# Second attention: value products moved ahead of a step's first scores

## The edit

In each step the value products stand first, ahead of the scores. The third and fourth turn stand behind the first and second unit; before, they stood ahead of the third unit and behind the value products. The lists of ScalarE (copies of the third and fourth turned weights) and VectorE (copy of the value products) and the counts that are waited for follow.

```diff
@@ -708,7 +708,7 @@
                     pe.wait_ge(maxed.sem, maxed.at(i, 4 * p + 2 * g - 2))
                     if g == 1:
 
-                        pe.wait_ge(out_ready.sem, out_ready.at(i, p - LAG_VALUE))
+                        pe.wait_ge(out_ready.sem, out_ready.at(i, p - LAG_VALUE + 1))
                     q = slice(b * S, (b + 1) * S)
                     for m, (qs, ks) in enumerate(((q_hi, k_hi), (q_hi, k_lo), (q_lo, k_hi))):
                         for e in range(2):
@@ -732,7 +732,7 @@
             def value(j, v, sched, first_one, i, p):
                 b = v // half
 
-                pe.wait_ge(maxed.sem, maxed.at(i, min(4 * p + 4, HEADS)))
+                pe.wait_ge(maxed.sem, maxed.at(i, min(4 * p, HEADS)))
                 if v % half == 0:
 
                     made_in = sched if b else full
@@ -758,16 +758,19 @@
                 for p in range(len(sched.slots)):
                     behind = lagging(p, LAG_VALUE, i)
                     lag = lagging(p, LAG_TURN, i)
+                    if behind:
+                        value(*behind, sched, first_one, i, p)
                     if p < STEPS:
                         score(i, p, sched, first_one, lag)
+                    elif lag:
+                        turn(*lag, 0)
+                        turn(*lag, 1)
                     units = units_of(sched, p)
                     for m in range(4):
-                        if behind and m == 3:
-                            value(*behind, sched, first_one, i, p)
-                        if lag and (m > 1 or p >= STEPS):
-                            turn(*lag, m)
                         for u, unit in units[m:m + 1] if m < 3 else units[m:]:
                             project(u, unit, sched, i)
+                        if lag and m < 2:
+                            turn(*lag, m + 2)
 
             def ahead(first, end):
                 for u in range(first, end):
@@ -853,12 +856,12 @@
                         if p < STEPS:
                             exp(i, 4 * p + m)
                         if lag and m == 3:
-                            keep_turned(*lag, 2)
+                            keep_turned(*lag, 3)
                         if m:
                             for args in units[m - 1:m]:
                                 take(*args, sched, i)
-                    if lag:
-                        keep_turned(*lag, 3)
+                        if lag and m == 1:
+                            keep_turned(*lag, 2)
                     for args in units[3:]:
                         take(*args, sched, i)
                     if isinstance(i, int) and i == 0 and p in (1, 3):
@@ -1014,6 +1017,9 @@
                 for p in range(len(sched.slots)):
                     units = units_of(sched, p)
                     g = 4 * p
+                    behind = lagging(p, LAG_VALUE, i)
+                    if behind:
+                        keep_group(*behind)
                     if p < STEPS:
                         for m in range(4):
                             find_max(i, g + m)
@@ -1028,10 +1034,7 @@
                     if j is not None:
                         router.add_z(dve, j)
                         router.moments(dve, router.averaged)
-                    behind = lagging(p, LAG_VALUE, i)
                     for m in range(4):
-                        if behind and m == 3:
-                            keep_group(*behind)
                         if p < STEPS:
                             norm(i, g + m)
                             if m < 3:
```

## The program it belongs to

```python
# _L1_xattn_ref, for every batch b and head h
Q = jnp.einsum('bqd,hdk->hbqk', q, w_qs)
K = jnp.einsum('bsd,hdk->hbsk', k, w_ks)
V = jnp.einsum('bsd,hdv->hbsv', v, w_vs)
scores = jnp.einsum('hbqk,hbsk->hbqs', Q, K) / scale
scores = jnp.where(attention_mask[None, :, :, :], -jnp.inf, scores)
attn = jax.nn.softmax(scores, axis=-1)
out = jnp.einsum('hbqs,hbsv->hbqv', attn, V)
cat = out.transpose(1, 2, 0, 3).reshape(b, qlen, h * vd)
lin = cat @ W_o.T + b_o
# then a residual, a normalisation with gamma and beta
```

## Where the time went without the edit

| What | before |
|---|---|
| median of 3 runs | 1465.75 us |
| lowest, highest | 1461.24, 1466.14 us |
| span of the profiled execution | 1489.2 us |
| own time of the profiled execution | not listed apart from the three runs |
| TensorE busy over the span | 1299.5 us, 87% |
| VectorE busy | 865.2 us, 58% |
| ScalarE busy | 821.1 us, 55% |
| scores of the second attention, first to last start | 650.6 to 1267.1 us |
| TensorE busy from 750 to 850 us | 98.45 of 100 us, granted clock 1.00 |

### One profiled run, no edit

How to read it: one execution, slowest core, us unless ns; L and a number is a source line. 1 busy time by engine, 2 the same in 40 slices (tenths; PEclk the granted TensorE clock), 3 DMA queues, 4 the chain that set the end, 5 groups by cost and what they waited for, 6 DMA issues and landing times. The chain is left out here.

```text
span 1489.2 us, 35357 instructions
## 1 busy us (share of the span) xinstructions
PE 1299.5 (87%) x10336; PEld 1012.5 (68%) x10336; DVE 865.2 (58%) x2869; ACT 821.1 (55%) x2242; POOL 448.6 (30%) x825
## 2 busy tenths in 40 slices
PE   5898889888449999979999999999999999459991
PEld 3666666666338888868777787878787877336661
DVE  4766566566335645687666767667666767322223
ACT  3887677777335655576555645565555655223332
POOL 6425554454312342530012121121312121322221
PEclk9999999999769999999999999999999999769996
DMA  7943133230043542410000000000000014312215
GB/s 223 365 133 112 54 112 101 68 112 12 12 136 131 198 141 105 122 37 24 12 13 23 11 12 11 14 20 12 23 11 23 0 40 171 125 39 62 64 61 146
DMA packets 45829, 115.03 MB, mean 77 GB/s; under 512 B 9048, under 2 KB 29208, under 8 KB 42044
## 3 DMA queue, kind: packets, MB, share of 16 engines
q1 hardware_dynamic: 38080, 97.26, 20.0%
q0 software_dynamic: 7168, 14.99, 3.1%
q10 hardware_dynamic: 480, 1.64, 0.4%
HBM read 70.42 MB, written 47.65 MB: 79 GB/s over the span
## 5 line engine op out<-in xcount | busy, mean ns | idle before, releaser
L844 ACT COPY b_prob_t<-b_ps_t 128x300 f32<-128x300 f32 x256 | 103.8, 406 | 150.7 <-PE b_ps_t L728 149.0
L836 ACT ACTIVATE b_prob<-b_prob,b_low 100x361 f32<-100x361 f32 x256 | 153.4, 600 | 20.0 <-DVE b_low L984 19.5
L1592 ACT ACTIVATE a_prob<-a_prob,a_low 100x361 f32<-100x361 f32 x256 | 153.3, 601 | 0.2 <-DVE a_low L1735 0.2
L660 PE MATMUL b_ps_p<-b_context_part,b_wk_part 128*128 128x362 f32 x768 | 150.1, 338 | 0.4 <-DVE b_keys_lo L915 0.4
L666 PE MATMUL b_ps_p<-b_wv_part,b_context_part 128*128 128x512 f32 (+1 forms) x576 | 149.7, 404 | 0.0
L1600 ACT COPY a_prob_t<-a_ps_t 128x300 f32<-128x300 f32 x256 | 97.5, 407 | 91.9 <-PE a_ps_t L1494 77.5
L984 DVE CUSTOM_DVE_ANT_0 b_prob<-b_ps_s,b_mask_bias 100x361 f32<-100x361 f32 x256 | 124.7, 531 | 38.3 <-PE b_ps_s L716 18.4
L1735 DVE CUSTOM_DVE_ANT_0 a_prob<-a_ps_s,a_mask_bias 100x361 f32<-100x361 f32 x256 | 121.4, 531 | 33.1 <-PE a_ps_s L1484 24.1
L728 PE MATMUL b_ps_t<-ident,b_prob 100*128 100x100 f32 x768 | 118.5, 263 | 12.8 <-ACT b_prob_t L844 9.7
L660 PEld LDWEIGHTS b_ps_p<-b_context_part,b_wk_part 128*128 128x128 f32 x768 | 125.3, 189 | 1.3 <-DVE b_keys_lo L915 0.7
L728 PEld LDWEIGHTS b_ps_t<-ident,b_prob 100*128 100x128 f32 x768 | 78.2, 142 | 59.4 <-issue 40.1
(11 more groups left out here) (307 smaller groups left out, 2641.9 us busy)
## 6 DMA issues: line engine op xcount, KB each, us to landing
rows_in<-zero SPq DMA_DIRECT2D x44, 514.0 KB, 6.1
w<-in_c_fc SPq DMA_DIRECT2D x8, 1024.0 KB, 7.0
w<-in_c_proj SPq DMA_DIRECT2D x8, 1024.0 KB, 5.7
a_context<-in_ctx SPq DMA_DIRECT2D x16, 361.0 KB, 3.6
b_context<-in_ctx SPq DMA_DIRECT2D x16, 361.0 KB
rows_in<-rows_in SPq DMA_DIRECT2D x8, 514.0 KB, 5.4
f_xe<-rows_in SPq DMA_DIRECT2D x8, 514.0 KB
f_xe<-rows_in SPq DMA_DIRECT2D x32, 128.5 KB
```

The source lines that it names most:

```text
L660: ins = nc.tensor.matmul(bank[:, 0:LN2], w_parts["k"][a][:, k, t * P:(t + 1) * P], cx_parts[s][b][:, k, :], start=m == 0, stop=m == DK * l ...
L836: nc.scalar.activation(prob[0:S, k, 0:L], prob[0:S, k, 0:L], ACT.Exp, bias=low[0:S, k:k + 1], scale=-1.0, accum_out=total[0:S, k:k + 1]).t ...
L1592: nc.scalar.activation(prob[0:S, k, 0:L], prob[0:S, k, 0:L], ACT.Exp, bias=low[0:S, k:k + 1], scale=-1.0, accum_out=total[0:S, h:h + 1]).t ...
```

## On the chip

Slower: a run takes 0.52% more time than it did.

| What | before | after |
|---|---|---|
| median | 1463.49 us (4 runs) | 1470.39 us (4 runs) |
| lowest, highest | 1459.85, 1466.14 us | 1469.13, 1472.38 us |
| ratio after to before, 95% interval | | 1.0052, 1.0032 to 1.0071 |
| time of the profiled execution, its span | | 1470.09 us, 1468.2 us |
| first scores to last scores of the second attention | 650.6 to 1267.1 us: 616.5 us | 622.5 to 1247.8 us: 625.3 us |

The account below looks back on a forecast made before the run. TensorE was taken to set the pace in the second attention. Turn joins gain 6.5 us, other turn waits 1.5 us, VectorE's late copy loses 5 us: a gain of 3 us, 1463 us, range 1453 to 1475 us in 8 cases of 10.

Parts of the forecast that it names:

- TensorE sets the pace: Second attention: TensorE is the bound; its waits total 14.4 us, under 1% of the kernel, so reordering cannot gain more from waits.
- A turn between projections: Fourth turn's new place, about 60 steps: 0.21 us against 0.32 us behind the value products, 6 to 7 us gained.
- Step 0 comes out even: Each step 0: the fourth turn's 0.86 us wait goes, the second scores wait about 0.9 us for VectorE's copy.
- The 3.17 us: Step 0: how late VectorE was said to come back to work, its copy of the value products then coming first.
- VectorE's late copy of the value products: Steps after an output projection and after the routing: 0.3 us in two steps of eight, 16 in all, 5 us lost.
- the other turn waits: TensorE's waits in front of turns, apart from the fourth turn's at step 0: some 1.5 us of them go.
- the sum: Whole kernel: 6.5 + 1.5 - 5, a gain of 3 us, giving 1463 us.
- The strongest way to a slower kernel: VectorE late in most steps: 0.3 us in all 60 costs 18 us, 1476 us; slower by over 0.5% had chance 0.24.

## Review

### Why the prediction was wrong

The prediction was 1463 us, a gain of 3 us on the 1465.75 us known then; the kernel took 1470.39 us, 6.9 us more than the 1463.49 us of before. The time lay inside the range (1453 to 1475 us); the direction was wrong.

**The main cause.** Before, the value products and the fourth turn (the transposition of the fourth head's softmax weights), about 1.5 us of TensorE work (1.19 and 0.31 us from start to start), stood ahead of the fourth unit of each step. They filled the time in which VectorE and ScalarE, one step's softmax behind, free what TensorE needs next. With the values at the step's start that filling is gone from the middle. In step 4, where VectorE does a residual and its moments ahead of its copies, TensorE's projection of queries waited 0.73 us for its PSUM bank in every pair. VectorE starts the copy that frees this bank as early as before, 6.4 us behind the step's first scores; it is TensorE that comes to the bank earlier. Step 4 grew from 10.19 to 11.02 us. In steps 5 to 7 the fourth turn stood one short unit behind the third and waited for ScalarE's copy of it, 0.39 us in step 7. With the value products alone put back, step 4 took 10.22 us and its queries didn't wait. With them at the start and the fourth turn a unit later in steps 5 to 7 the kernel took 1467.95 us, and with VectorE's copy in step 4 put ahead of the residual besides (the repaired kernel below), 1463.09 us, level with the kernel before at 1463.27 us. So taking these two waits away is worth as much as the loss. Which of the two is larger stays open: 4.9 us by the medians for the one in step 4 and 2.4 us for the turn's, 3.9 and 4.0 us in the traces.

The looped pair's 1.13 us divide as follows, us a pair, each kind of work counted from its start to the next start less the idle time shown:

| | before | after |
|---|---|---|
| idle time shown in front of TensorE's work | 0.93 | 2.38 |
| turns | 9.75 | 9.36 |
| projections of queries, with the waits that no idle entry shows | 5.10 | 5.42 |
| all the rest | 64.87 | 64.62 |

Point by point:

- *TensorE sets the pace and waits for only 14.4 us in the stage, so reordering can gain little from waits.* Right. It also meant that any new wait is a loss, which the prediction didn't follow up: the waits in front of the turns, scores and value products, with the new one in front of the queries, were 23.2 us after the change.
- *A turn between projections costs 0.11 us less than one behind the value products; 6 to 7 us in all.* The sign was right and the size about double. The two instances compared stood ahead of different projections. Sorted by what follows, a turn behind the values held TensorE 0.25 us ahead of keys and 0.31 us ahead of queries; one between units held it 0.20 and 0.26 us. That is 0.05 us a turn, 3 us in 60 steps, and agrees with the 0.39 us a pair of the table. The values cost 1.19 us ahead of scores as ahead of a turn, as assumed. Steps 1 and 2, with hardly a new wait, gained 0.06 and 0.13 us.
- *Step 0 comes out even: a wait of 0.86 us goes, one of 0.9 us comes.* It gained 0.41 us. The first wait went. The second, of the second scores for VectorE's copy, was 0.2 us at most and came in two pairs of six, since VectorE was back 1.9 to 2.6 us after its last work there. The 3.17 us that the prediction took as its lateness are the idle time in front of it; the scores had been ready for 1.9 us of them. A wait that the prediction didn't have came too: the value products at the head of step 1 waited 0.28 us a pair for ScalarE's copy.
- *VectorE's late copy of the value products costs 0.3 us in two steps of eight.* The steps were right, 3 and 7; the waits were 0.51 and 0.17 us, 0.68 us a pair against 0.6.
- *1.5 us of the other turn waits go.* Failed: outside step 0 of the looped pairs the turns waited 6.5 us before and 6.6 us after. In six pairs 2.3 us of waits for ScalarE came in step 7, where the turns had not waited before, and took the place of those that went.
- **The step that failed** is the sum's list of new waits. It held only the copy that the diff's changed count names, and took the place that the value products left for free. The waits for a projection bank in step 4 (0.73 us) and for ScalarE's copies in step 7 (0.39 us) weren't in it: 1.1 us of visible wait a pair, 6.7 us in six pairs. Added to the sum, with a gain from the turns that is 3.5 us smaller, they make plus 7 us of minus 3, an estimate from these rows. That this comes so near the measured 6.9 us is in part luck: step 0's gain, the turn waits that did not go and the 1.6 us that the last pair lost are not in it.
- *The strongest way to a slower kernel was VectorE late with this copy in most steps, 1476 us.* The number was nearer than the forecast's; of the mechanism a part was right. The copy held TensorE in steps 3 and 7 only, not in most.

How the two halves hang together the sum had not asked at all. With only the values moved the kernel took 1494.48 us (30.6 us lost), since the fourth turn then waited for a copy that ScalarE makes behind its last exponential, 20.7 us of waits for ScalarE's copies in six pairs. With only the turns moved it took 1475.19 us (11.3 us lost). Each change is a loss, and together they cancel most of it.

What stays open: in the repaired kernel the second scores still waited 5.4 us in six pairs for VectorE's copy of the value products. Taking the output projection behind that copy, in the changed kernel, removed the wait in steps 3 and 7 and cost 8 us more than the change: that VectorE work then no longer ran while TensorE made the value products, and it delayed the exponentials and with them the third turn. The last pair's 1.6 us is not in the prediction's sum: with the value products alone put back that pair took 54.5 us from its first scores to those of its last step, as before, and in the repaired kernel 56.1 us, as with the change. Step 6 of the looped pairs, 0.20 us longer than before, didn't get shorter with the fourth turn a unit later. That the second scores wait for the copy at all is a property of this layout, not tried otherwise: the Trainium skill, PSUM — Partial Sum Buffer, section PSUM bank collisions raise a hardware error, says that two engines may not be in the same bank and quadrant at once. No run here shows it.

The repeating waits of step 4 are of the kind that the Trainium skill describes in Perfetto Trace Analysis, section Optimization Strategy (under Identifying Performance Opportunities): the same gap again and again on the engine that should be saturated can mean that there isn't enough SBUF or PSUM for the next tile. The trace agrees: 4.4 us in six waits of 0.71 to 0.75 us, each for one of three projection banks. A fourth bank was not tried; the wait went when VectorE freed the bank earlier.

### What to carry to other kernels

Before moving a block of work on the engine that sets the pace, list for every instruction behind its old place what that instruction waits for, and how much of the wait the block covered; the counts in the diff name only the waits at the new place. Look first at steps where another engine has extra work: there the idle time comes up. Price a join from instances with the same neighbour on both sides, and test the halves of a change apart, since either may depend on the other.

### What the runs showed of the hardware

A wait of TensorE isn't always shown as idle time: queries ahead of a turn that had to wait for ScalarE's copy stood 0.93 us from start to start with no idle entry, against 0.67 us ahead of a turn that didn't wait. The distance between starts shows what the idle column leaves out.

At the turn of the hardware loop VectorE stood idle for up to 3.3 us in the kernel before, five times in six pairs, though in the one read (970.25 us) the scores that it needed had ended 1.9 us earlier; elsewhere it starts on them after 0.22 us. After the change the same gap was 1.9 to 2.6 us. What it does in that time no run here shows.

With VectorE's residual moved in all pairs, the last one too, the granted clock was 0.5 (1.2 GHz) for 10.2 us inside the last pair. The first two matmuls of a score group took 0.62 us together there, against 0.41 us at clock 1.00 (2.4 GHz).
